# Moving 64 columns of the B product from GpSimd to VectorE in the two mamba scans that carry LSTM steps

## The edit

In layers 1 and 2, which carry LSTM steps, SPLIT goes from 256 to 320 columns and GpSimd's share from 256 to 192. Layer 0 had 320 and 192 already and keeps them. TensorE's two broadcast matmuls and ScalarE's copy change their widths with it; tiles, order and semaphores stay.

```diff
@@ -1252,7 +1252,7 @@
     PRE_EVERY = 4
     CHUNKS = GROUPS
     TURNS = CHUNKS * NSTATE
-    SPLIT = GT - (256 if lstm else 192)
+    SPLIT = GT - 192
     AHEAD = 4
```

## The program it belongs to

```python
def step(h, inp):                      # one mamba layer, NL = 3, DIN = 256 channels, DST = 16 states
    dt_t, B_t, C_t, u_t = inp
    dA = jnp.exp(dt_t[..., None] * A)
    h = dA * h + (dt_t * u_t)[..., None] * B_t[:, None, :]
    y = jnp.einsum('bcn,bn->bc', h, C_t)
    return (h, y)
...
def step(carry, xt):                   # the LSTM, one direction, H2 = 64, 128 steps
    h, c = carry
    g = xt @ wih.T + h @ whh.T + bih + bhh
    i, f, gg, o = jnp.split(g, 4, axis=-1)
    c = jax.nn.sigmoid(f) * c + jax.nn.sigmoid(i) * jnp.tanh(gg)
    h = jax.nn.sigmoid(o) * jnp.tanh(c)
    return ((h, c), h)
```

## Where the time went without the edit

| what | number |
|---|---|
| time, median of 3 runs | 2821.89 us |
| profiled execution | 2814.15 us, span 2812.4 us, mean granted TensorE clock 0.802 |
| busy in the whole span | PE 2147.7 us (76%), DVE 1501.0 us (53%), POOL 1185.5 us (42%), ACT 960.3 us (34%) |
| L1405 scan, DVE, 128x512 | x384, mean 1217 ns |
| L1314 product with C, POOL, 128x1024 | x192, mean 2351 ns |
| busy from 1950 to 2000 us (scan of layer 1) | PE 48.16, POOL 47.98, DVE 43.39, ACT 25.99 us, granted clock 1.00 |
| busy from 1600 to 1650 us (scan of layer 0) | PE 36.69, POOL 47.52, DVE 45.59, ACT 32.27 us, granted clock 1.00 |

### One profiled run, no edit

The page is one execution under the profiler, slowest core; times in us unless marked ns, Lnnn a source line. Parts: engine busy times, 40 slices in busy tenths (PEclk is TensorE's granted clock), DMA queues, the critical chain, the costliest instruction groups (busy, mean ns, idle before and its releaser), DMA issues. The chain is left out here.

```text
span 2812.4 us, 41657 instructions
## 1 busy us (share of the span) xinstructions
PE 2147.7 (76%) x14854; PEld 1446.1 (51%) x14854; DVE 1501.0 (53%) x3212; ACT 960.3 (34%) x2233; POOL 1185.5 (42%) x1118
## 2 busy tenths in 40 slices
PE   6999967999999756793645776389985699954791
PEld 4666744677787644692411223155551455643450
DVE  2343348766653022121468995778866788633352
ACT  2211112344444311241254663545536355300110
POOL 3011114544445414004107994089960799613104
PEclk7655558999999765696768998689996799955896
DMA  5000011211111000481002220022210222100562
GB/s 204 0 0 0 0 42 19 45 32 32 32 32 43 17 6 28 117 225 51 21 4 66 81 74 28 2 70 74 71 35 4 57 71 73 42 7 18 154 194 60
DMA packets 195585, 149.64 MB, mean 53 GB/s; under 512 B 93095, under 2 KB 154867, under 8 KB 193826
## 3 DMA queue, kind: packets, MB, share of 16 engines
q1 hardware_dynamic: 190802, 138.49, 17.5%
q0 software_dynamic: 4608, 8.86, 1.1%
HBM read 108.68 MB, written 39.19 MB: 53 GB/s over the span
## 5 line engine op out<-in xcount | busy, mean ns | idle before, releaser
L1405 DVE TENSOR_TENSOR_SCAN mc_states<-psum,mc_dbu 128x512 f32<-128x512 f32 x384 | 459.4, 1217 | 47.4 <-issue 30.1
L1314 POOL TENSOR_TENSOR mc_hc<-mc_states,mc_c_sb 128x1024 f32<-128x1024 f32 x192 | 451.4, 2351 | 41.6 <-DVE mc_states L1405 36.0
L1443 PE MATMUL psum<-mc_hc,ident 128*128 128x512 f32 x768 | 411.9, 633 | 52.2 <-POOL mc_hc L1314 52.2
L1325 ACT ACTIVATE psum<-dt,a 128x508 f32<-128x508 f32 x384 | 261.7, 687 | 20.2 <-DVE mc_states L1405 19.2
L1304 POOL TENSOR_TENSOR mc_dbu<-dtu,mc_b_sb 128x512 f32<-128x512 f32 (+1 forms) x192 | 226.9, 1182 | 8.7 <-ACT mc_b_sb L1332 8.7
L594 POOL TENSOR_TENSOR fw_tmp<-zeros 128x30 f32<-128x30 f32 (+14 forms) x240 | 121.8, 507 | 256.5 <-DMA zeros<-fw_blocks 238.3
L1710 POOL DMA_INDIRECT c_y<-slots_y,slots x64 | 64.2, 1003 | 330.5 <-PEq L1705 311.6
L1443 PEld LDWEIGHTS psum<-mc_hc,ident 128*128 128x128 f32 x768 | 122.6, 191 | 116.8 <-POOL mc_hc L1314 75.0
L189 POOL TENSOR_TENSOR t_rstd<-t_var,neg_half 128x4 f32<-128x4 f32 x32 | 32.3, 1009 | 288.8 <-DVE t_var L51 288.8
L1426 PE MATMUL psum<-bc,select 96*128 96x256 bf16 (+1 forms) x192 | 52.3, 272 | 122.0 <-PEq L35 120.6
L598 POOL TENSOR_TENSOR zeros<-zeros,fw_tmp 128x30 f32<-128x30 f32 (+14 forms) x240 | 133.5, 556 | 18.8
(11 more groups left out here) (387 smaller groups left out, 4676.5 us busy)
## 6 DMA issues: line engine op xcount, KB each, us to landing
mc_c_sb<-c_rows SPq DMA_DIRECT2D x192, 256.0 KB, 3.2
e_w<-in_L_ffn_ew SPq DMA_DIRECT2D x64, 256.0 KB, 3.3
slots_x<-zeros SPq DMA_DIRECT2D x12, 1024.0 KB, 12.7
e_x<-slots_x SPq DMA_DIRECT2D x96, 128.0 KB, 2.3
slots_y<-e_y SPq DMA_DIRECT2D x96, 128.0 KB, 1.9
e_w<-in_L_ffn_w SPq DMA_DIRECT2D x64, 128.0 KB, 2.2
fw_blocks<-fw_A SPq DMA_DIRECT2D x128, 32.0 KB, 1.7
zeros<-fw_blocks SPq DMA_DIRECT2D x8, 512.0 KB, 3.8
```

Source lines behind the costliest of these rows:

```text
L1314: nc.gpsimd.tensor_tensor(hc[:, k % 2], states[:, k % 2], c_sb[:, k % AHEAD, :].unsqueeze(1).to_broadcast([P, HALVES, GT]), ALU.mult).then ...
L1325: nc.scalar.activation(decay4[:, f, :, 1:P], z["dt"][:, f, cols].rearrange("p (b t) -> p b t", b=GS)[:, :, 1:P], ACT.Exp, scale=z["a"][:, ...
L1405: nc.vector.tensor_tensor_scan(out=states[:, k % 2, f, :], data0=decay_ps[:, f, :], data1=dbu[:, k % 2, f, :], initial=0.0, op0=ALU.mult, ...
L1443: last = nc.tensor.matmul(y_ps[:, f, :], m.ident, hc[:, k % 2, f, :], start=False, stop=(n == NSTATE - 1), skip_group_check=True)
```

## Forecast, written ahead of the run

GpSimd was taken to bound the scans of layers 1 and 2; some 110 turns, each falling from 3.55 to about 3.35 us, save 22 us, other stages unchanged, giving 2800 us, range 2792 to 2812 us.

## On the chip

Run time went down by 0.61%.

| | before | after |
|---|---|---|
| time, median | 2821.61 us (8 runs, 2804.65 to 2827.12) | 2800.38 us (8 runs, 2795.10 to 2809.46) |
| ratio | 1 | 0.9939, 95% interval 0.9918 to 0.9960 |
| profiled execution | 2814.15 us, span 2812.4 us | 2796.22 us, span 2794.5 us |
| scans of layers 1 and 2, first to last product with C | 233.96 + 233.72 = 467.7 us | 228.81 + 227.46 = 456.3 us |
| turn inside a chunk | 3.54 us | 3.32 us |

The ratio stands for 17 us, with 11 to 23 us in the interval; the medians differ by 21 us. A "boundary" is here the distance between the two starts of the product with C on GpSimd between which the long pause of a chunk change falls.

What follows compares the result with a forecast made beforehand.

Steps and rivals of the forecast that it cites:

- GpSimd sets the pace: Scans of layers 1 and 2, mid-chunk: GpSimd's back-to-back work sets 3.55 us a turn; the narrower form alone allows 3.27 us.
- VectorE's longer product fits in its wait: Scans of layers 1 and 2: VectorE's product grows by 0.14 us, inside its 0.45 us of waiting each turn.
- A new limit at 3.33 us stops the gain: Turns of layers 1 and 2 stop short of GpSimd's 3.27 us, at 3.33 us as seen just behind a chunk boundary.
- the latency loop of the LSTM: Hidden state, gate matmuls, tanh, parts, scan, hidden state: said to bind a turn at 3.33 us behind a boundary.
- 110 turns times 0.20 us is 22 us: Some 110 of 128 turns, bound by GpSimd, fall from 3.55 to about 3.35 us, saving 22 us, all on the path.
- The drain stays: The other turns of the 128 lie at chunk boundaries, where the drain was to stay; no saving was counted there.
- The rival in which the longer VectorE product, the LSTM loop and TensorE's broadcasts form one chain: Each of 128 turns gets 0.1 us longer, giving about 2834 us; chance of slower by over 0.3%: 0.02.
- a lower granted clock in these stretches: Rival's alternative: the granted clock falls in the scans of layers 1 and 2; about 2834 us, chance of slower 0.02.

## Afterwards

### Why the prediction was right

The main cause of the gain is that GpSimd bound the turns of both LSTM-carrying scans and that its piece of the B product became 0.28 us shorter: the turn, from one product with C on GpSimd to the next, fell from 3.54 to 3.32 us, and the time from 2821.61 to 2800.38 us (ratio 0.9939, 0.9918 to 0.9960). The forecast was 2800 us.

Each scan has 64 turns in four chunks of 16. At the three inner boundaries of a scan, VectorE closes a chunk with the product y = sum x gate, and TensorE waits for it before it runs the skip path, the matmuls that open the next chunk.

- GpSimd sets the pace. Right. With a share of 224 columns the turn was 3.40 us, half way; with 192 columns and TensorE relieved of work it was 3.27 us, just what GpSimd's two instructions need.
- VectorE's longer product fits in its wait. Right. Its product went from 0.67 to 0.80 us and the wait of 0.45 us ahead of the scan vanished. Even at 0.87 us (a share of 160 columns on GpSimd) the turn stayed at 3.32 us.
- A new limit at 3.33 us stops the gain. The number was right and the reason wrong. The prediction named the latency loop of the LSTM (hidden state, gates, tanh, parts, scan) and mentioned TensorE only as allowing about the same. When three quarters of TensorE's sum over the states for one channel half were left out, which is work outside that loop, the turn fell to 3.27 us, and the loop itself ran in 3.17 us where GpSimd did not hold it up. So TensorE's stream of instructions was the limit. The wait of `parts` (VectorE's products of gates and cell) that was read as the loop's latency was a wait for gate matmuls that stood in TensorE's queue.
- 110 turns times 0.20 us is 22 us. This came out as 23.5 us for the turns outside the inner boundaries: the two scans less those boundaries took 430.6 us before and 407.1 us after.
- "The drain stays" at the boundaries, so that they cost what they cost before. This is the step that failed. The six inner boundaries took 37.0 us before and 49.2 us after in the first traces (39.9 us in a second trace of the kernel before, 49.2 us in one of the kernel after). So the scans got shorter by only 11.4 us in one pair of traces and 15.4 us in the other.

Two things lengthened the six boundaries by 12.2 us in the first traces, about 6 us each. First, GpSimd's backlog of 0.99 us behind the scans used to cover part of the pause, and after the change it is 0.08 us. With matmuls put into TensorE's wait, so that the clock stayed at full speed in both kernels, a boundary took 5.6 us with 256 columns and 6.6 us with 192, 1.0 us more at each of six. Second, TensorE's granted clock fell to 0.50 (1.2 GHz) behind its idle stretch at all six inner boundaries of the kernel after, where two or three of six had it before; the skip path took up to 3.68 us in place of 1.98 us. Filling the stretch in the kernel after took 1.5 to 1.7 us off each boundary, 9.4 us off the six, and in the kernel before 3.3 us off the six of the first trace. What the filling is worth in the whole time is not shown: the kernel after took 2794.42 us with it and 2798.74 us without, within each other's intervals.

Behind the lost backlog stands TensorE's lack of spare time. Its turn of 3.32 us has no room for the skip path of about 1.9 us a chunk, which in turns of 3.54 us is made up over the next turns. With the closing product halved and taken a turn earlier, which leaves neither idle stretch nor fallen clock, the skip path still lengthened a boundary by 1.8 us with 192 columns and by 0.3 us with 256, and the 64 columns were worth 15.4 us in the scans (13.2 us in the medians); with TensorE relieved of three quarters of one half's sum as well, 28.6 us.

That the whole came out at the forecast although the scans gave 11.4 to 15.4 us has a part in luck. Outside the scans the kernel after was shorter by 0.4 to 1.4 us between them and by 1.1 to 1.9 us behind them, for which no experiment was made. The stages ahead of the scan of layer 1 begin it between 1838.4 and 1844.3 us in the four traces, in no order of kernel. That makes 13 to 19 us in place of the forecast 22 us, inside the interval of the ratio (11 to 23 us) but at its lower side. Part of the scatter is the same clock: the scan of layer 0, which the change does not touch, took 213.2 us in three of the four traces and 216.5 us in the fourth, where two of its boundaries fell. The medians of the kernel before lay at 2812 to 2822 us in different sessions.

The rival in which the longer VectorE product, the LSTM loop and TensorE's broadcasts form one chain of longer turns (2834 us) did not come about. Its other half, a lower granted clock in these stretches, did come about at the boundaries, at about 1.6 us each.

### What to carry to other kernels

Moving work off the engine that sets the pace is worth only the distance to the next full engine, and that engine is best found by asking what its own stream needs from start to start (here TensorE, 3.32 us a turn), not by following the wait that the profile shows in front of another engine's instruction. A slow engine's backlog hides pauses elsewhere, and the slack that it leaves the others absorbs occasional extra work: sum the gain over the steady turns and then price every boundary again, for it has to be paid openly once the slack is gone. Here the better lever was the boundary itself: halving the product that closes a chunk and taking it a turn earlier took 25 us off the kernel after (2773.43 against 2798.74 us), more than the change did.

### What the hardware showed that was not expected

- Whether TensorE's clock falls at a boundary is not told by the length of the idle stretch alone. It fell to 0.50 behind an idle stretch of 1.54 us in the kernel after. In the kernel before, the stretch was 1.84 us at all six inner boundaries, and the clock fell behind two of them and stayed at 1.00 behind four. In the scan of layer 0 it stayed at 1.00 behind 2.05 us, where the skip path took 1.98 us.
- The pattern repeated in one kernel and not in the other. The kernel after showed its six fallen boundaries in a second execution again, to within 0.1 us, while the kernel before showed two fallen ones in one execution and three in the other. What decides it was not tried.
- Less work on TensorE can go with a longer kernel. With three quarters of one half's sum left out of the kernel before, its boundaries took 7.3 to 8.4 us, and the scans of layers 1 and 2 spanned 481.1 us, where the full kernel's two traces had 5.6 to 8.5 us and spans of 467.7 and 471.7 us. This was one execution, and the clock's fall at these boundaries changes from one to the next.
- TensorE's busy share did not show its spare time. It read 25.00 of 25 us in the kernel before from 1935 to 1960 us, at a turn of 3.54 us, and 10.00 of 10 us in the kernel after from 1925 to 1935 us, at 3.32 us.
